# Graph-attention products and sums on VectorE: seven destination tiles in one operation, or three at a time

### What is the reference?

```python
def gat_conv(x, W, a_src, a_dst, bias, src, dst):      # H = 4 heads, C = 32
    h = (x @ W).reshape(N, H, C)
    alpha_s = jnp.einsum('nhc,hc->nh', h, a_src)
    alpha_d = jnp.einsum('nhc,hc->nh', h, a_dst)
    e = jax.nn.leaky_relu(alpha_s[src] + alpha_d[dst], 0.2)
    e_max = jax.ops.segment_max(e, dst, num_segments=N)
    e_exp = jnp.exp(e - e_max[dst])
    denom = jax.ops.segment_sum(e_exp, dst, num_segments=N)
    alpha = e_exp / (denom[dst] + 1e-16)
    out = jax.ops.segment_sum(h[src] * alpha[:, :, None], dst, num_segments=N)
    return out.reshape(N, H * C) + bias
```

### What was edited?

The five large operations of a unit are cut along the tiles of the band into pieces of 3, 3 and 1 tiles (396, 396 and 132 elements a partition) where a DenseRows is built beside the pass, that is in the two GAT passes. In the attention pass step is 7 and each operation stays one. The waits between the groups of operations stay where they were: after the last product or rescaling, and after the first addition.

```diff
+        step = 3 if beside is not None else B7
...
                 for half, dst in ((0, first), (1, second)):
-                    part = slice(half * B7, (half + 1) * B7)
-                    ins = dve.tensor_tensor(by_head(dst[:, :, :]), by_head(got[:, part, 0:VB]),
-                                            weight[:, part, :].unsqueeze(3).broadcast_to([P, B7, heads, dim + 1]),
-                                            ALU.mult)
+                    for at, n in split(B7, step):
+                        part = slice(half * B7 + at, half * B7 + at + n)
+                        ins = dve.tensor_tensor(by_head(dst[:, at:at + n, :]), by_head(got[:, part, 0:VB]),
+                                                weight[:, part, :].unsqueeze(3).broadcast_to(
+                                                    [P, n, heads, dim + 1]), ALU.mult)
                 ins.then_inc(ga.used, 1)
-                c(dve.tensor_tensor(by_head(acc[:, :, :]), by_head(acc[:, :, :]),
-                                    share.unsqueeze(3).broadcast_to([P, B7, heads, dim + 1]), ALU.mult))
-                c(dve.tensor_tensor(second[:, :, :], first[:, :, :], second[:, :, :], ALU.add))
-                dve.tensor_tensor(acc[:, :, :], acc[:, :, :], second[:, :, :], ALU.add)
+                for at, n in split(B7, step):
+                    part = slice(at, at + n)
+                    scaled = c.go(dve.tensor_tensor(by_head(acc[:, part, :]), by_head(acc[:, part, :]),
+                                                    share[:, part, :].unsqueeze(3).broadcast_to(
+                                                        [P, n, heads, dim + 1]), ALU.mult))
+                c.until(scaled)
+                for at, n in split(B7, step):
+                    part = slice(at, at + n)
+                    paired = c.go(dve.tensor_tensor(second[:, part, :], first[:, part, :], second[:, part, :],
+                                                    ALU.add))
+                c.until(paired)
+                for at, n in split(B7, step):
+                    part = slice(at, at + n)
+                    dve.tensor_tensor(acc[:, part, :], acc[:, part, :], second[:, part, :], ALU.add)
                 c.reset()
```

### Where does the old version spend its time?

How to read it: one execution, slowest core, us unless ns; L and a number is a source line. 1 busy time by engine, 2 the same in 40 slices (tenths; PEclk the granted TensorE clock), 3 DMA queues, 4 the chain that set the end, 5 groups by cost and what they waited for, 6 DMA issues and landing times. The chain is left out here.

```text
span 13923.9 us, 96648 instructions
## 1 busy us (share of the span) xinstructions
PE 3653.1 (26%) x15751; PEld 2442.2 (18%) x15850; DVE 7013.8 (50%) x11171; ACT 2577.8 (19%) x6544; POOL 7848.3 (56%) x7838
## 2 busy tenths in 40 slices
PE   2011112223321222322692100000042111111787
PEld 1011111222210122222341100000021111111343
DVE  8673445556544555555203556666552222222777
ACT  0410222333311222332000000000000000000686
POOL 0114767777757677775001677777605677777013
PEclk9998555666655556665895555555575555555899
DMA  0001464444525444444570374444402633334776
GB/s 2 10 26 41 82 77 95 95 96 106 100 59 69 86 96 96 101 101 84 186 260 28 96 104 112 112 112 112 103 3 92 92 106 108 106 105 102 225 259 219
DMA packets 840656, 1414.45 MB, mean 102 GB/s; under 512 B 191956, under 2 KB 623802, under 8 KB 827672
## 3 DMA queue, kind: packets, MB, share of 16 engines
q0 software_dynamic: 277856, 659.70, 23.7%
q10 hardware_dynamic: 448192, 336.76, 9.6%
q1 hardware_dynamic: 114552, 417.44, 8.7%
HBM read 1058.01 MB, written 355.29 MB: 102 GB/s over the span
## 5 line engine op out<-in xcount | busy, mean ns | idle before, releaser
L851 POOL DMA_INDIRECT ring<-gat_table,index x3640 | 3856.0, 1059 | 1227.3 <-issue 1043.4
L851 POOL DMA_INDIRECT ring<-b_table,index x1820 | 1730.5, 951 | 670.2 <-issue 516.8
L851 POOL DMA_INDIRECT ring<-kv_table,index x1820 | 1721.9, 946 | 591.8 <-issue 526.2
L982 PE MATMUL pairs<-hot_lo,hot_hi 128*128 128x128 f32 x6272 | 945.4, 324 | 1402.2 <-ACT hot_lo L1012 1401.4
L1012 ACT ACTIVATE hot_lo<-hot_lo,wt 128x128 f32<-128x128 f32 x3136 | 928.5, 387 | 1337.2 <-remote 1171.1
L982 PEld LDWEIGHTS pairs<-hot_lo,hot_hi 128*128 128x128 f32 x6272 | 919.9, 238 | 1455.6 <-issue 1454.0
L1649 DVE TENSOR_TENSOR tb<-bt,att 128x1792 f32 x130 | 263.1, 2024 | 1664.3 <-DVEq L107 1664.3
L976 PE MATMUL pairs<-nil 128*128 128x512 bf16 x686 | 342.3, 598 | 2374.2 <-ACT dstage L1021 2328.4
L1131 ACT ACTIVATE p<-x 128x56 f32<-128x56 f32 (+1 forms) x390 | 98.3, 252 | 4591.5 <-DVE x L1075 4591.5
L1671 PE MATMUL bt<-ident,ring 128*128 128x128 f32 x1820 | 417.8, 422 | 1932.2 <-PEq L107 1932.2
L1082 DVE TENSOR_TENSOR first<-ring,p 128x924 f32<-128x924 f32 (+1 forms) x390 | 441.8, 1133 | 850.8 <-DVEq L107 836.1
(11 more groups left out here) (373 smaller groups left out, 8914.9 us busy)
## 6 DMA issues: line engine op xcount, KB each, us to landing
kept_ring<-kept SPq DMA_DIRECT2D x260, 896.0 KB, 4.6
dense_weights<-dstage ACTq DMA_DIRECT2D x196, 1024.0 KB
mat<-dense_weights SPq DMA_DIRECT2D x98, 1568.0 KB, 6.2
kept<-tb ACTq DMA_DIRECT2D x132, 896.0 KB
ring<-gat_table,index POOLq DMA_INDIRECT x3640
ring<-kv_table,index POOLq DMA_INDIRECT x1820
ring<-b_table,index POOLq DMA_INDIRECT x1820
index<-slot_src SPq DMA_DIRECT2D x536, 4.8 KB
```

The costliest lines, as they stand in the source:

```text
L851: pool.indirect_dma_start(self.ring[:, r * UG + i, :], None, self.table, bass.IndirectOffsetOnAxis(self.index[:, half, at:at + 1], 0)).the ...
L982: mm = pe.matmul(self.ps[:, b, i * P:(i + 1) * P], self.hot_hi[:, 4 * b + i, :], self.hot_lo[:, 4 * b + i, :], start=False, stop=False, sk ...
```

### What were the times without the change?

| what | value |
|---|---|
| time, median of 3 runs | 13921.81 us |
| profiled execution: its own time, its span | 13925.74 us, 13923.9 us |
| GpSimd (POOL) busy | 7848.3 us, 56% |
| VectorE (DVE) busy | 7013.8 us, 50% |
| TensorE busy | 3653.1 us, 26% |
| ScalarE (ACT) busy | 2577.8 us, 19% |
| gathers of the two GAT passes (gat_table), 3640 | 3856.0 us busy, first and last start at 1305.8 and 6526.8 us |
| gathers of the attention pass (kv_table), 1820 | 1721.9 us busy, 7757.6 to 10057.7 us |

### What happened to the run time?

The kernel now needs 1.3% less time.

After the change the kernel takes 13733.76 us (median of four runs, 13731.27 to 13739.49). Against the kernel before on the same chip the ratio is 0.9865, with a 95% interval of 0.9848 to 0.9882: 188 us less.

What follows compares the result with a forecast made beforehand. GpSimd, issuing the row gathers of the graph-attention passes back to back, was taken to bound the kernel. Winning 0.8 us in each of 260 units, 205 us, was to give 13,715 us, with a range of 13,630 to 13,850.

Steps and rivals of the forecast that it cites:

- GpSimd's gathers bound the passes: Graph-attention passes: GpSimd issues row gathers back to back, busy 1856 us in 1400 to 4000 us, waiting 87 us on semaphores.
- a gather waits for the VectorE operation in progress: GAT passes: a gather starting inside a 924-element VectorE operation takes 1.82 us, not 0.94, ending 0.81 us after it.
- beside a 512-element operation a gather stays at 0.94 us: GAT passes: beside a 512-element VectorE operation of 0.72 us, a gather keeps its undisturbed 0.94 us.
- 0.8 us of about 1.6 us a unit would be won, and 0.8 remain: GAT gathers: waits cost about 1.6 us a unit; cutting leaves 0.8 and wins 0.8, 205 us over 260 units.
- The wait on entering the burst: Cut operations of a GAT unit: a gather waits 0.3 us on entering VectorE's burst.
- later ones: Later gather waits in the burst: 0.1 to 0.2 us each, the 1.16 us gather period nearly equalling three pieces.
- any of the five operations holds gathers: VectorE's burst in a GAT unit: gathers starting inside one of the five 924-element operations (1.12 us) take 1.82 us.
- a third of the gain would be left if the gathers just missed each boundary: Cut operations of the GAT passes: if gathers just miss each boundary, only a third of the 205 us comes.
- VectorE might become the late engine: GAT units: scaling on ScalarE and burst in sequence make VectorE late, adding 0.7 us, 14,100 us; slower had chance 0.04.

### Why was the prediction right, and which of its terms was not?

The main cause of the 188 us: in the two GAT passes GpSimd issues 3640 row gathers back to back and sets the pace, and a gather that starts while VectorE runs an operation with both inputs in SBUF has to wait for that operation's end. Cutting the operations from 1.12 us into pieces of 0.57, 0.57 and 0.29 us cut the mean gather from 1059 to 1004 ns, 201 us over both passes. In the kernel before, 669 of these gathers took over 0.96 us, and 663 of them ended 0.80 to 0.84 us after the end of a VectorE operation. (A unit is a band's two edges for each destination, 14 gathers and five large VectorE operations, its burst; the two passes have 260 units.)

Time followed the gathers through every kernel that was run. In this table the saving of time is (1 - ratio) x 13,922 us, and that of the gathers is the fall of their busy time (gat_table and kv_table together) against the kernel before:

| kernel | time saved, us | gathers shorter by, us | VectorE busy, us |
|---|---|---|---|
| the change (3, 3, 1 tiles everywhere) | 188 | 202 | 7187.6 |
| only products and rescaling cut | 192 | 198 | 7121.6 |
| only additions cut | 24 | 15 | 7081.7 |
| change, additions as one reduction | 223 | 225 | 7392.6 |
| change, 0.7 us more on VectorE a unit | 184 | 206 | 7347.2 |
| 4, 3 tiles | 210 | 213 | 7112.7 |
| 2, 2, 2, 1 tiles | 277 | 301 | 7283.8 |
| 2, 2, 2, 1 tiles in products and rescaling, additions whole | 226 | 207 | 7185.9 |
| one tile | -43 | -63 | 7546.9 |
| one tile, with two more pauses | 327 | 320 | 7581.2 |
| 2, 2, 2, 1 tiles and the reduction | 361 | 354 | 7447.3 |
| change, attention pass in SBUF, whole | 47 | 53 | 7187.0 |
| change, attention pass in SBUF, cut | 145 | 161 | 7282.4 |

The two columns agree within 25 us in every row, and VectorE's busy time, 7013.8 us before, has no such relation.

Point by point:

- That GpSimd's gathers bound the passes: right, by the table, and by the run that put 0.7 us more of VectorE work into each of the 260 units: it took 13733.69 us, 0.9868 of the kernel before on its chip, where the change took 0.9865.
- That a gather waits for the VectorE operation in progress and ends 0.82 us after it: right. It is the two SBUF inputs that matter, not VectorE's activity: moving the attention pass's operands from PSUM to SBUF raised its gathers from 946 to 1028 ns at the same work, and under a one-input reduction of 3.33 us gathers took 0.94 us. The Trainium skill states this rule in "SBUF — State Buffer", section "Who interferes with whom".
- That beside a 512-element operation a gather stays at 0.94 us: misread, at little cost. Those operations of the one-hot products have two SBUF inputs as well. The gather that was read starts at the same moment as the operation (2522.85 us). Over both passes 30 of the 420 us that gathers took above 0.945 us each lie under these operations, which the change leaves whole. A gather that starts inside one of them, before the one that was read, waits for its end, 2521.73 us, and ends 0.82 us after it:

```profile
2521.05 0.68 DVE L964 TENSOR_TENSOR hot_lo<-lo,ramp 128x512 f32<-128x512 f32 x1
2521.49 1.06 POOL L851 DMA_INDIRECT ring<-gat_table,index  x1 [0.30 <-issue]
```

- That 0.8 us of about 1.6 us a unit would be won, and 0.8 remain: right. Above 0.945 us each, the gathers took 420 us before and 219 us after, 1.62 and 0.84 us a unit, and 201 / 260 = 0.77 us was won. (The forecast wrote 260 x 0.8 = 205 us; the product is 208.) Its make-up was near. The wait on entering the burst was put at 0.3 us and later ones at 0.1 to 0.2 us. On average, gathers that waited for a piece of the first product waited 0.25 us, of the second 0.36, of the rescaling 0.18, and of each addition 0.04. The wait in the second product is the longer one because the next gather comes 1.12 us after the boundary at which the one before was let in (0.82 us to its end, 0.30 us of issue), while the three pieces repeat every 1.17 us and each starts some 0.09 us before the end of the one ahead of it. In one burst that gather, at 2507.51 us, came just after a piece had started (2507.47 us) and lost 0.41 us.
- That any of the five operations holds gathers, so that all five are worth cutting: true of the mechanism, but hardly of this kernel. Of the 420 us above, 350 lie under the products and the rescaling, 31 under the first addition and none under the second. With the first three alone cut the ratio was 0.9862, the change's 0.9865; with the additions alone cut it was 0.9983. VectorE pauses at a semaphore before each addition, and a gather that is let in at one boundary is followed by the next 1.12 us later, which is when a 1.12 us operation ends: most gathers met those pauses already.
- That a third of the gain would be left if the gathers just missed each boundary: didn't happen. They missed one boundary in the products and hardly waited from the rescaling's end on.
- That VectorE might become the late engine: didn't happen; it still waited 536 us for rows between 1400 and 4000 us (667.8 before). Its burst grew by about 0.7 us, at no cost.
- The 13 us between the gathers' 201 us and the time's 188: 8.5 us of them are more idle time before the GAT gathers (1227.3 to 1235.8 us). The rest is open.

What stays open: why a gather is let in between pieces that start 0.35 us apart (264 elements) and passed over between pieces that start 0.21 us apart (132 elements). The runs show only that it happens, and that a pause ends it: with every operation in one-tile pieces the kernel took 1.0031 of the time before, and with two more pauses a unit 0.9765.

### What carries over to other kernels?

When GpSimd issues gathers back to back and sets the pace, look at their durations beside VectorE's operations on the timeline; a mean above the undisturbed time is time of the kernel, even if VectorE is half idle. Give VectorE's long operations at most one SBUF input there (PSUM, or a reduction), or cut them into pieces whose rhythm fits the gathers' own (here 1.25 us); not into the smallest pieces without a pause. Cut only what gathers really wait for: here that was three of the five operations, and with two-tile pieces in those three the first addition as well (0.9838 with the additions whole, 0.9801 with them cut).

### What did the runs show of the hardware that was not expected?

- A row of pieces of 132 elements, 0.21 us apart, held gathers so long that one took 3.83 us, 2.9 us above the undisturbed 0.94, until VectorE paused at a semaphore. With a pause after every seven pieces the longest gather fell from 3.83 to 1.60 us, and the kernel from 1.0031 to 0.9765 of the time before.
- GpSimd and VectorE fall into step: where VectorE's boundaries repeat every 1.25 us, as with pieces of 264 elements, gathers pass at 0.94 us without a wait. The 512-element operations of the one-hot products show that each side gives way: beside no starting gather they take some 0.68 us and start some 0.60 us apart, and the one that starts together with a gather (2522.85 us in the kernel before) takes 0.72 us and its successor starts 0.65 us later. A pair of them with one gather beside it then takes 1.25 us, the gathers' own period, and the gathers from 2522.85 to 2529.10 us all take 0.94 or 0.95 us.
- The pause of some 0.03 us that a semaphore wait puts between two operations on VectorE is enough for a gather to get in without a wait (0.94 us between additions of 1.12 us).
